# Rope attention: a head's last 64 query numbers, cosine and sine products laid under each other

## The diff under test

Chunk 2 is laid out anew. Before, `turned_q[:, 2, v, :]` held product v (0 cosine, 1 sine) of both heads, 64 rows each; each head then took one 64-row product for v = 0 and one for v = 1. Now `turned_q[:, 2, h, :]` holds both products of head h, cosine in rows 0 to 63 and sine in rows 64 to 127; each head takes one 128-row product. `Z` is laid to match: three blocks of 64 columns for each head. VectorE writes chunk 2 in four operations on 64 rows (`rotate_rest`) in place of two on 128 rows, the two of head 1 after the maxima of the step before. In `bi_end` the fold of `Z` writes into both banks, and ScalarE keeps it in one copy in place of two.

```diff
-                            m = pe.matmul(ps_Z[h * CTX:(h + 1) * CTX, v * CTX:(v + 1) * CTX],
+                            m = pe.matmul((ps_Z, ps_N)[h][v * CTX:(v + 1) * CTX, D + 2 * CTX:D + 3 * CTX],
...
-                    act.activation(Z[:, pair, 4 * CTX:6 * CTX], ps_Z[:, 0:2 * CTX], ACT.Copy)
-                    act.activation(Z[:, pair, 0:2 * CTX], ps_Z[:, D:D + 2 * CTX], ACT.Copy).then_inc(z_kept, 1)
+                    act.activation(Z[:, pair, 0:3 * CTX], ps_Z[:, D:D + 3 * CTX], ACT.Copy).then_inc(z_kept, 1)
...
-                    dve.tensor_copy(Z[:, pair, 2 * CTX:4 * CTX], ps_N[:, D:D + 2 * CTX]).then_inc(n_kept, 1)
+                    dve.tensor_copy(Z[:, pair, 3 * CTX:6 * CTX], ps_N[:, D:D + 3 * CTX]).then_inc(n_kept, 1)
...
+            turned_by = lambda n: 8 * (n // 3) + (2, 4, 8)[n % 3]
...
-                            pe.wait_ge(turned_ready, 2 * (n - 1))
+                            pe.wait_ge(turned_ready, turned_by(n - 2))
...
-                        pe.wait_ge(turned_ready, 6 * p + (4 if first else 6))
+                        pe.wait_ge(turned_ready, turned_by(3 * p + (1 if first else 2)))
                         if first and p:
                             pe.wait_ge(zq_kept, p)
-                        for v in range(2):
+                        if first:
+                            for v in range(2):
+                                for h in range(2):
+                                    pe.matmul(ps_z[rows(h), :], Z[:, p % RA_PAIRS, (3 * h + v) * CTX:(3 * h + v + 1) * CTX],
+                                              turned_q[:, h, v, :], start=(v == 0), stop=False)
+                        else:
                             for h in range(2):
-                                if first:
-                                    m = pe.matmul(ps_z[rows(h), :], Z[:, p % RA_PAIRS, (2 * h + v) * CTX:(2 * h + v + 1) * CTX],
-                                                  turned_q[:, h, v, :], start=(v == 0), stop=False)
-                                else:
-                                    m = pe.matmul(ps_z[rows(h), :], Z[rows(h), p % RA_PAIRS, (4 + v) * CTX:(5 + v) * CTX],
-                                                  turned_q[rows(h), 2, v, :], start=False, stop=(v == 1))
-                        if not first:
+                                m = pe.matmul(ps_z[rows(h), :], Z[:, p % RA_PAIRS, (3 * h + 2) * CTX:(3 * h + 3) * CTX],
+                                              turned_q[:, 2, h, :], start=False, stop=True)
                             m.then_inc(zq_made, 1)
...
+                    def rotate_rest(p, h):
+                        if h == 0:
+                            dve.wait_ge(q_made, 3 * p + 3)
+                        for v in range(2):
+                            dve.tensor_tensor(by_batch(turned_q[rows(v), 2, h, :]), by_batch(ps_q[(3 * p + 2) % 2][rows(h), :]),
+                                              tables[v][rows(h), 1, :].unsqueeze(1).to_broadcast([CTX, 2, SEQ]),
+                                              ALU.mult).then_inc(turned_ready, 1)
...
                             rotate(p, 1)
-                            rotate(p, 2)
+                            rotate_rest(p, 0)
                         if back:
                             maxima(p - 1, 1)
+                        if new:
+                            rotate_rest(p, 1)
+                        if back:
                             normalise(p - 1, 1, 0)
                             normalise(p - 1, 1, 1)
```

More of the change, by code:

```diff
@@ L2513, in _ @@
                             pe.wait_ge(out_read, 4)
-                            pe.wait_ge(turned_ready, 6 * STEPS)
+                            pe.wait_ge(turned_ready, turned_by(3 * STEPS - 1))
                             pe.wait_ge(zq_kept, STEPS)
```

## The computation

```python
q_big = jnp.einsum('bshk,hkq->bshq', q_hk, w_kc_q)            # 16 heads, 192 numbers per query
q_big = q_big * cos_q + _rotate_half(q_big) * sin_q
q_r = jnp.einsum('bshq,hqr->bhsr', q_big, W_qr)               # 192 -> 64
k_r = jnp.einsum('bld,hdr->bhlr', kv_r, W_kr)                 # kv_r has 64 context features
scores = jnp.einsum('bhsr,bhlr->bhsl', q_r, k_r)
attn = jax.nn.softmax(scores, axis=-1)
ctx_c = jnp.einsum('bhsl,bld->bhsd', attn, kv_r)
ctx = jnp.einsum('bhsd,hkd->bhsk', ctx_c, w_kc_kv)            # then @ Wo.T
```

## Where the time went without the edit

| | |
|---|---|
| time, median of 3 runs | 1471.35 us (1469.23 to 1472.22) |
| profiled execution, its own time | 1472.43 us |
| its span | 1470.6 us |
| mean granted TensorE clock | 0.976 |
| PE busy in the span | 1384.9 us (94%) |
| DVE busy | 1075.6 us (73%) |
| ACT busy | 977.2 us (66%) |
| PE busy from 1250 to 1350 us (inside the 16 steps) | 100.00 of 100 us, clock 1.00 |
| DVE busy from 1250 to 1350 us | 57.11 of 100 us |
| ACT busy from 1250 to 1350 us | 46.56 of 100 us |

### Profiler output for the unedited kernel

One profiled execution on the slowest core, in us unless ns is written; L12 is line 12 of the kernel. 1 busy time (PEld: TensorE's weight loads), 2 busy tenths in 40 slices (PEclk: granted clock), 3 DMA queues, 4 the chain that ended last, 5 costly groups with the idle time before them and its releaser, 6 DMA issues. The chain is left out here.

```text
span 1470.6 us, 23646 instructions
## 1 busy us (share of the span) xinstructions
PE 1384.9 (94%) x7384; PEld 907.5 (62%) x7384; DVE 1075.6 (73%) x1739; ACT 977.2 (66%) x2068; POOL 787.7 (54%) x643
## 2 busy tenths in 40 slices
PE   6799999999999997996999999899998999999995
PEld 2578777877778773543555545555556855556663
DVE  4576666677667677586999988799896666565555
ACT  6777777776777762498998949799891334544442
POOL 5578787877787873202998940498894100000001
PEclk9899999999999999997999999999999999999997
DMA  7111011101011102001000000300001200000000
GB/s 275 35 36 36 29 36 36 36 29 35 30 36 36 36 8 71 2 0 64 1 1 1 1 0 1 132 0 1 1 1 38 86 1 1 1 1 1 1 0 29
DMA packets 19629, 42.75 MB, mean 29 GB/s; under 512 B 4604, under 2 KB 7876, under 8 KB 18788
## 3 DMA queue, kind: packets, MB, share of 16 engines
q1 hardware_dynamic: 19556, 41.83, 8.5%
HBM read 40.58 MB, written 1.05 MB: 28 GB/s over the span
## 5 line engine op out<-in xcount | busy, mean ns | idle before, releaser
L851 POOL TENSOR_TENSOR m2h_G<-m2h_G,m_cb 128x768 f32<-128x768 f32 x128 | 233.6, 1825 | 76.9 <-ACT m2h_G L893 76.8
L1053 DVE SCALAR_TENSOR_TENSOR m2h_conv<-m2h_ps_x,m_vec,m2h_conv 128x506 f32<-128x506 f32 (+2 forms) x192 | 143.1, 745 | 113.1 <-ACT m2h_conv L903 104.8
L893 ACT ACTIVATE m2h_G<-m2h_ps_diff,m_minus_cum_tok 128x256 f32<-128x256 f32 (+1 forms) x512 | 173.8, 423 | 31.1 <-PE m2h_ps_diff L969 30.6
L1694 POOL TENSOR_TENSOR fmr_state<-fmr_state,fmr_c_row 128x512 f32<-128x512 f32 x128 | 159.6, 1275 | 25.2 <-DVE fmr_state L1755 25.2
L1694 POOL TENSOR_TENSOR bmr_state<-bmr_state,bmr_c_row 128x512 f32<-128x512 f32 x128 | 159.7, 1277 | 24.5 <-DVE bmr_state L1755 24.5
L2364 POOL TENSOR_SCALAR rah_var_eps<-rah_mean_var 128x2 f32<-128x2 f32 x8 | 1.8, 230 | 278.3 <-DVE rah_mean_var L2678 278.3
L1814 PE MATMUL bmr_ps_y<-bmr_state,ident 128*128 128x512 f32 x256 | 127.6, 598 | 0.2
L1814 PE MATMUL fmr_ps_y<-fmr_state,ident 128*128 128x512 f32 x256 | 126.5, 594 | 0.2
L936 PE MATMUL m2h_ps_out<-m_wo,m2h_hidden 128*128 (+1 forms) x512 | 121.0, 379 | 0.1
L1755 DVE TENSOR_TENSOR_SCAN fmr_state<-fmr_decay,fmr_ps_inp 128x512 f32<-128x512 f32 x96 | 110.2, 1200 | 11.8 <-PE fmr_ps_inp L1802 8.7
L1755 DVE TENSOR_TENSOR_SCAN bmr_state<-bmr_decay,bmr_ps_inp 128x512 f32<-128x512 f32 x96 | 110.3, 1200 | 10.2 <-PE bmr_ps_inp L1802 6.2
(11 more groups left out here) (400 smaller groups left out, 3532.1 us busy)
## 6 DMA issues: line engine op xcount, KB each, us to landing
m_w<-in_m_w SPq DMA_DIRECT2D x64, 256.0 KB, 2.5
raw_w<-in_ra_w SPq DMA_DIRECT2D x8, 768.0 KB, 5.6
m_wo<-in_m_wo SPq DMA_DIRECT2D x1, 4096.0 KB, 16.9
m2s_factors<-in_L_ffn_factors SPq DMA_DIRECT2D x1, 2048.0 KB, 7.8
raw_w_r<-in_ra_w_r SPq DMA_DIRECT2D x8, 176.0 KB, 3.3
x_feat<-in_x_feat SPq DMA_DIRECT2D x1, 1024.0 KB, 5.1
x_tok<-in_x_tok SPq DMA_DIRECT2D x1, 1024.0 KB, 20.7
bm_w_xz<-in_fm_w_xz SPq DMA_DIRECT2D x1, 1024.0 KB, 5.6
```

The costliest lines, as they stand in the source:

```text
L851: pool.tensor_tensor(G[:, q, b, :, :], G[:, q, b, :, :], chip.m2_cb[:, 2 * half + b, :].unsqueeze(1).to_broadcast([P, 2, M2_BLOCKS]), ALU. ...
L893: e = act.activation(G[:, q, b, h, lo:hi], ps_diff[:, n % 2, lo:hi], ACT.Exp, bias=chip.m2_minus_cum_tok[:, 4 * half + 2 * b + j, h, bass. ...
L1053: m = dve.scalar_tensor_tensor(out=out, in0=ps_x[:, :].rearrange("p (b t) -> p b t", b=2)[:, :, 0:SEQ - back], scalar=chip.m2_vec[:, bass. ...
L1694: pool.tensor_tensor(state[:, j, :], state[:, j, :], c_row[:, S % 2, :], ALU.mult).then_inc(read_ready, 1)
```

## A guess before measuring

The prediction took TensorE to bound the 16 steps; 0.86 us saved in each of 15 steps, nothing in the first and no wait for VectorE, made 12.9 us off, 1471.35 to 1458.5 us, range 1456.3 to 1463.5.

## Timing with the edit

Run time went down by 0.77%.

| | before | after |
|---|---|---|
| time, median | 1471.78 us (1469.23 to 1474.37, 4 runs) | 1461.07 us (1460.34 to 1461.68, 4 runs) |
| ratio to before | | 0.9923, 95% interval 0.9908 to 0.9938 |
| profiled execution, its time and span | 1472.43 and 1470.6 us | 1461.68 and 1459.9 us |
| mean granted TensorE clock | 0.976 | 0.979 |
| one step, in the middle of the 16 | 14.59 us | 13.81 us |

A forecast was written before the change was run, and what follows sets the result against it.

The forecast's parts named there:

- TensorE sets the pace of the steps: In the 16 steps TensorE was taken as busy 100 us of 100 at full clock, VectorE only 57.
- 0.86 us is saved a step: Chunk-2 products on TensorE: 8 records become 4, two side-by-side pairs, so 1.86 us falls to about 1.0 us.
- VectorE's two extra operations cost TensorE nothing: Each step: head 1's operations end at 1294.75, before TensorE wants them at about 1295.0; the wait stays nil.
- 0.25 us of slack: Margin each step between the end of head 1's VectorE operations and TensorE's need for them: 0.25 us.
- the first step saves nothing: First step: chunk-2 products start 0.8 us later, and their 1.0 us ends where the 1.93 us ended.
- The sum: Whole kernel: 15 x 0.86 = 12.9 us off, 1471.35 to 1458.5 us.
- the weight fold: The fold of Z loses a short ScalarE copy per pair, gains a few VectorE columns: under 1 us in all.

The follow-up runs named there:

- the fourth run: The changed kernel with one more f32 product in step 0 only, put where TensorE waits 1.07 us for the four VectorE operations; 1460.88 us.

## Review

### Why the time fell by 10.7 us and not by 12.9

The main cause of the gain is what the prediction named: the products of chunk 2. The kernel before spent 8 matmul records on them in each of 16 steps (the profile lists an f32 product as two), the changed one 4. With VectorE's work put back as it was and only these shorter products kept (the operands then do not fit, and only the time counts), the kernel took 1455.6 us, 16.2 us less than before, and a step fell from 14.59 to 13.59 us. With the products put back and only VectorE's part kept it took 1475.5 us, 3.7 us more than before. The changed kernel has both and took 1461.1 us.

**That TensorE sets the pace of the steps** was right for the kernel before. In the changed one the chain passes through VectorE once a step: it leaves TensorE at the end of the chunk-2 projection (1287.61 us in one step) and comes back with the last of the four operations (1291.86 us), 4.25 of the step's 13.81 us.

**That 0.86 us is saved a step** (four pairs of records at 0.43 us become two) had the right mechanism and too small a size: it was 1.00 us. The two heads do run side by side: the four records of L2460 take 1.08 us, and the one product added in the fourth run, two records of 128 rows and 128 columns, takes 1.13 us (L2451). Making each 128-row product twice brought back just 0.86 us (13.59 to 14.45 us, one run) and not the other 0.14. That part comes from the shape: 0.10 us lies in the group and 0.04 us in the context products behind it. The old products took 64 rows and 64 columns, the context products behind them take 128 rows and 64 columns, and their weight loads started only when the old group had gone (0.81 us idle); behind products of their own shape they start during the group, 0.42 us ahead of the context products. For the same number of records that makes 1.86 us against 1.76 us.

**That VectorE's two extra operations cost TensorE nothing** is the step that failed. On 64 rows an operation is as long as on 128 (0.68 us each, where one of 256 columns on 128 rows, L2704 of the kernel before, takes 0.42 us), but not as close to the next one. The prediction let them start 0.61 us apart, as the 128-row ones do, and so had 0.25 us of slack. In the changed kernel the two of one head start 0.71 to 0.73 us apart, the maxima between them start 0.71 us after the operation ahead, and the operation behind the maxima 1.32 us after them, where 1.2 us was reckoned. From the start of the first of the four to the end of the last it is 4.16 us, where the prediction's figures make 3.71: 0.45 us more, against a slack of 0.25. The last operation ends at 1291.80 and TensorE, ready at about 1291.64, starts at 1291.86: 0.22 us of wait in each step in the middle. In these runs the extra is paid wherever an operation starts at other rows than the one ahead of it. With all four writing the rows that they read, the two of one head were 0.61 us apart and the step was 13.59 us; with all four moving rows 0 to 63 to 64 to 127 or back, the two of one head were again 0.61 us apart, and it was 0.70 us only where the rows changed, from one head to the other and from head 0 to the maxima. The layout of the change (cosine in rows 0 to 63, sine in rows 64 to 127, for each head) changes the first row at the second, third and fourth of these operations and at the maxima between them. The first one starts at the same rows as the operation ahead; in a step in the middle it waits for TensorE's projection, in the kernel before too. In all the traces of the steps it is the same: where VectorE waits for no other engine, an operation starts 0.59 to 0.62 us after one of 512 columns, 0.07 to 0.09 us before that one's end, if its input and its output start at the same rows as that one's, and 0.70 to 0.73 us after it, 0.02 to 0.04 us behind its end, if one of them starts at the other half.

**That the first step saves nothing** was nearly right: the products of chunk 2 came 1.14 us later where 0.8 was reckoned (TensorE waited 1.07 us for the four operations), and the scores came 7.71 us after the first VectorE operation of the step, not 7.43, so it lost 0.3 us. In the second step the wait was 0.49 us. In the last step, where VectorE also scales x ahead of its chunks, it was 0.44 us, and the step became only 0.50 us shorter (15.47 to 14.97 us).

**The sum** in the profiled executions, with steps counted from 0 and from the starts of the chunk-2 products: the first projection started 0.2 us earlier, which is not shown to come from the weight fold, as that start lies anywhere from 1171.1 to 1175.5 us over the traces; from there to the products of step 1 it took 21.85 us where it had taken 19.43, a loss of 2.4 us (0.3 in step 0, 1.6 by a spell at half clock, 0.55 by the wait in step 1); steps 2 to 14 gave 10.1 us (203.5 to 193.4 us, 13 x 0.78); the last step gave 0.5; the part from the last chunk-2 product on took 56.4 us against 58.7, 1.0 of that the shorter product and the rest at a clock of 0.87 where it had been 0.81. That is 10.7 us. The spell and the better clock at the end nearly cancel, and neither is shown to come from the change.

Against the prediction's 15 x 0.86 = 12.9 us: the products gave 15 x 1.00 = 15.0 us, the waits for VectorE in steps 1 to 15 took 4.0 us of it and step 0 another 0.3. The time, 1461.07 us, lay inside the range of 1456.3 to 1463.5, 2.6 us above the predicted 1458.5. That it came so near is in part luck: the product was reckoned 0.14 us a step too small and the wait 0.22 us too small, so the two errors worked against each other. With the wait at nothing and the products as they were, the kernel took 1455.6 us, which lies below the range.

### What to carry to other kernels

Here products on 64 rows cost as much as products on 128 (8 records in 1.86 us against 1.87 us): stacking two of them under each other took 1.00 us off a step, and the neighbours of the group should be looked at too, since behind a group of the same shape the next weights were loaded during it, 0.42 us ahead of their products. Before data is laid out for that, read the other engine's order of work: here a chain of VectorE operations of 512 columns that alternated between row halves lost the overlap of one with the next, about 0.11 us each time and, once the slack of 0.25 us was used up, 0.22 us of wait per step. That slack was worked out from operations 0.61 us apart, all starting at the same rows; the new ones, at changing rows, started 0.71 to 0.73 us apart.

### What the runs showed of the hardware that was not expected

- VectorE operations of 512 columns start 0.61 us apart when each starts at the same rows as the one ahead, on 64 rows and on 128, and 0.70 to 0.73 us apart when the first row of the input or of the output changes between 0 and 64. Moving data between row halves cost nothing more: two such operations that both move their rows start 0.61 to 0.62 us apart.
- Behind 8 records of 128 rows and 64 columns, context products of the same shape started 1.76 us after the group's start, behind 8 records of 64 rows and 64 columns 1.86 us.
- From about 1182.7 to 1186.1 us the changed kernel's trace shows TensorE at half clock (granted 0.50), and the scores in it took 2.06 us, where they take 1.14 us at clock 1.00 in the kernel before. Ahead of it TensorE had waited 1.07 us and then 0.70 us. The kernel with the products put back waited 1.08 us and 0.70 us at that place and stayed at full clock (1.00 from 1181 to 1188 us), so these waits alone do not explain it.
